# Gated cross-attention block: batches in quads, with the skip and the keys made by 64x64 tiles

## The edit

Work goes by quads of four batches. x is loaded twice: into `up` by halves of the partitions (batches 0 and 1 of a quad in partitions 0 to 63, batches 2 and 3 in 64 to 127), where it is normalized in place, and into `x_all` in the order of the results, for the residual. A pair t = 2q + p of scores is now made of batches 4q + p and 4q + 2 + p; a result u is made of batches 2u and 2u + 1. Skip and keys are products of 64x64 weights, four for a quad, each in a quarter of the array. Scores have four banks; the turned probabilities and the second layer share banks with the attention sums. Reciprocals, statistics and powers are made for two tiles at a time. The loads have a new order and all but the weights are on one queue, GpSimd scales four pairs of the first layer norm, the gates are spread by a product, and the orders of all engines in fill and tail are new.

```diff
-    score_w = sbuf("score_w", [P, P])
-    skip_w = sbuf("skip_w", [P, P])
+    score_w = sbuf("score_w", [P, C])
+    skip_w = sbuf("skip_w", [P, C])
-    ps_scores = [bank(f"ps_scores{b}", [P, NT, M]) for b in range(2)]
-    ps_probs_t = [bank(f"ps_probs_t{b}", [P, N]) for b in range(2)]
-    ps_attn = [bank(f"ps_attn{k}", [P, N]) for k in range(2)]
-    ps_ffn = [bank(f"ps_ffn{k}", [P, N]) for k in range(2)]
+    ps_scores = [[bank(f"ps_scores{k}{b}", [P, NT, M]) for b in range(2)] for k in range(2)]
+    ps_attn = [bank(f"ps_attn{r}", [P, N]) for r in range(2)]
+    ps_turned = bank("ps_turned", [P, N])
+    ps_ffn = bank("ps_ffn", [P, N])
+    def ffn_bank(u):
+        return late_ffn.get(u, ps_ffn if u % 2 == 0 else ps_attn[0])
+    def turned_bank(t, b):
+        if b == 0:
+            return ps_turned
+        return ps_ffn if t < 4 else ps_attn[1] if t not in LATE_TURNS else scores_flat[1][1]
...
 # SyncE: the loads
-            load_x(0)
-            load_x(1)
-            load_x(2)
-            sp.dma_start(signs_raw[:, :, :], ...)
-            for t in range(3, PAIRS):
-                load_x(t)
+            def load_x_quad(q):
+                for h, half in enumerate(halves):
+                    sp.dma_start(up[half, 2 * q:2 * q + 2, :], x_halves[h][:, q, :, :]).then_inc(x_loaded[q + 1], 16)
+            load_x(0)
+            load_x(1)
+            load_ctx(0)
+            load_x_quad(1)
+            (three loads of the gates)
+            load_ctx(1)
+            load_ctx(2)
+            load_x_quad(2)
+            load_x_quad(3)
+            load_residual(0)
+            load_residual(1)
+            sp.wait_ge(x_loaded[3], 32)
+            sp.dma_start(signs_raw[:, :, :], ...)
+            load_residual(2)
+            load_x_quad(4)
+            load_x_quad(5)
...
 # TensorE
-            def skip(t):
-                if t >= 2:
-                    pe.wait_ge(x1_ready, t - 1)
-                pe.matmul(ps_attn[t % 2][:, :], skip_w[:, :], up[:, t, :], start=True, stop=False,
-                          skip_group_check=True)
+            def skip(q):
+                if q == 0:
+                    pe.wait_ge(w_ready, 2)
+                    pe.wait_ge(vals_ready, len(VALUE_GROUPS))
+                else:
+                    pe.wait_ge(x1_ready, 2 * q)
+                if q >= 2:
+                    pe.wait_ge(probs_t_ready[1], 2 * q + (2 if 2 * q + 1 not in LATE_TURNS else 1))
+                if 2 <= q <= 5:
+                    pe.wait_ge(out_ready, 2 * q - 2)
+                for p in range(2):
+                    for r, rows in enumerate(halves):
+                        pe.matmul(ps_attn[r][halves[p], :], skip_w[rows, :], up[rows, 2 * q + p, :],
+                                  start=True, stop=False, skip_group_check=True)
-            for t in range(4, PAIRS):
-                scores(t)
-                values(t - 2)
-                ffn(t - 4)
-                turn_probs(t - 1, 0)
-                turn_probs(t - 1, 1)
-                skip(t)
+            for q in range(4, QUADS - 1):
+                v, f = q - 2, q - 3
+                scores(2 * q)
+                scores(2 * q + 1)
+                skip(v)
+                values(2 * v)
+                values(2 * v + 1)
+                turn_probs(2 * q - 2, 0)
+                ffn(2 * f, 0)
+                turn_probs(2 * q - 2, 1)
+                turn_probs(2 * q - 1, 0)
+                ffn(2 * f + 1, 0)
+                ffn(2 * f, 1)
+                ffn(2 * f + 1, 1)
+                turn_probs(2 * q - 1, 1)
...
 # VectorE
-            def invert(t, b):
-                dve.wait_ge(exp_ready, 2 * t + b + 1)
-                nc.vector.reciprocal(inv_sums[:, t, b, :], sums[:, t, b, :]).then_inc(inv_ready, 1)
+            def invert(t):
+                dve.wait_ge(exp_ready, 2 * t + 2)
+                nc.vector.reciprocal(inv_sums[:, t, :, :], sums[:, t, :, :]).then_inc(inv_ready, 1)
...
 # GpSimd
+            def normalize_first(t):
+                pool.wait_ge(first_rstd_ready, t + 1)
+                nc.gpsimd.tensor_scalar(up[:, t, :], up[:, t, :], first_minus_mean[:, t:t + 1], first_rstd[:, t:t + 1],
+                                        ALU.add, ALU.mult).then_inc(up_ready_of_pool, 1)
```

More of the change, by code:

```diff
@@ L116, in flamingo_gated_block @@
         vals_made = sem("vals_made")
-        first_keys_ready = sem("first_keys_ready")
-        keys_ready = sem("keys_ready")
+        keys_ready = [sem(f"keys_ready{p}") for p in range(2)]
         vals_ready = sem("vals_ready")
@@ L146, in flamingo_gated_block, with part_of, scales_x, round_columns @@
         block = stack.enter_context(nc.Block())
[L148 to L152, removed]
+        def part_of(parts, q):
+            return [first <= q < end for first, end in parts].index(True)
+        def scales_x(g):
+            return ALONE <= 2 * g + 2 < PAIRS
+        def round_columns(g):
+            return slice(0 if scales_x(g) else 2, 4)
+        def wait_for_up(engine, t):
+            if t in POOL_PAIRS:
+                engine.wait_ge(up_ready_of_pool, POOL_PAIRS.index(t) + 1)
+            else:
+                engine.wait_ge(up_ready, t + 1 - sum(p < t for p in POOL_PAIRS))
+        def store_last(engine, p):
+            engine.wait_ge(out_ready, LAST)
+            engine.dma_start(out_results[halves[p], LAST - 1, :], x_all[halves[p], LAST - 1, :]).then_inc(stored, 16)
+            for k, (cols, _) in enumerate(last_halves):
+                engine.wait_ge(out_ready, LAST + 1 + k)
+                engine.dma_start(out_results[halves[p], LAST, cols], x_all[halves[p], LAST, cols]).then_inc(stored, 16)
         @block.sync
@@ new lines, in _ @@
+            load_residual(2)
+            load_x_quad(4)
+            load_x_quad(5)
+            for v in range(QUADS - 2):
+                if v + 3 < QUADS:
+                    load_residual(v + 3)
+                if v + 6 < QUADS:
+                    load_x_quad(v + 6)
+                turn_hi(2 * v)
+                turn_hi(2 * v + 1)
+                turn_lo(2 * v)
+                turn_lo(2 * v + 1)
+                if v >= 1:
+                    store(v - 1)
+            turn_hi(LAST - 3)
@@ L210, in make_values @@
-            def make_values(k, held):
+                    pe.wait_ge(score_w_ready, 1)
+                else:
+                    for ready in keys_ready:
+                        pe.wait_ge(ready, k)
+                for s in range(2):
+                    for p, rows in enumerate(halves):
+                        mm = pe.matmul(ps_keys[p][halves[s], 0:(end - first) * M], score_w[rows, :],
+                                       ctx_in[rows, 2 * first + s:2 * end:2, :],
+                                       start=True, stop=True, skip_group_check=True)
@@ L211, in make_values @@
+                mm.then_inc(keys_made, 1)
+            def make_values(k):
                 first, end = VALUE_GROUPS[k]
-                pe.wait_ge(ctx_loaded[ctx_part(end - 1)], 16)
+                pe.wait_ge(ctx_loaded[part_of(CTX_PARTS, end - 1)], 16)
                 if k == 0:
                     pe.wait_ge(w_ready, 2)
-                else:
[L216 to L221, removed]
+                elif k == 1:
+                    pe.wait_ge(tanh_ready, 1)
+                    pe.wait_ge(scale_ready, 1)
+                else:
+                    pe.wait_ge(keys_ready[k - 2], len(KEY_GROUPS))
+                for i, u in enumerate(range(2 * first, 2 * end)):
+                    mm = pe.matmul(ps_values[k][:, i * P:(i + 1) * P], ctx_in[:, u, :], value_w[:, :],
+                                   start=True, stop=True)
@@ L250, in turn_probs, with values @@
                 for j in range(NT):
-                    mm = pe.transpose(ps_probs_t[b][:, j * P:(j + 1) * P], probs[:, t % 2, b, j, :], ident[:, :])
+                    mm = pe.transpose(held[:, j * P:(j + 1) * P], probs[:, t % 4, b, j, :], ident[:, :])
                 mm.then_inc(probs_turned, 1)
[L254 to L260, removed]
+            def values(u):
+                q, r = u // 2, u % 2
+                pe.wait_ge(probs_t_ready[r], 2 * q + 2)
+                for p, half in enumerate(halves):
+                    mm = pe.matmul(ps_attn[r][half, :], vals[:, u, half], probs_t[:, p, r, :],
@@ L320, in _ @@
-            keep_warm(2)
+            multiply_w()
+            keep_warm(1)
+            make_keys(0)
             scores(0)
+            turn_w()
+            spread_gates()
+            scores(1)
             make_keys(1)
-            make_values(0, ps_values)
-            skip(0)
-            scores(1)
+            make_values(0)
+            make_values(1)
             make_keys(2)
-            make_values(1, ps_values)
+            scores(2)
+            make_values(2)
+            make_values(3)
@@ L329, in _ @@
+            scores(3)
             turn_probs(0, 0)
             turn_probs(0, 1)
-            skip(1)
-            scores(2)
-            values(0)
```

(277 more changed lines are left out.)

576 lines of the change are left out of this document (301 added, 275 removed).

## The computation

```python
# x (32, 64, 512), ctx (32, 64, 128), W* (64, 64), kernel (512, 512) of 0 or 1; all float32
def xattn(up, ctx):                                   # up = layernorm(x)
    q = einsum('oc,bcn->bon', Wq, up)
    k = einsum('oc,bcm->bom', Wk, ctx)
    v = einsum('oc,bcm->bom', Wv, ctx)
    attention = softmax(einsum('bcn,bcm->bnm', q, k) / sqrt(64), axis=-1)
    return einsum('oc,bcn->bon', Wskip, up) + einsum('bnm,bcm->bcn', attention, v)

def ffn(y):                                           # y = layernorm(x)
    return scale * einsum('bsi,if->bsf', y, kernel * 2.0 - 1.0)

x = x + tanh(g_xattn) * xattn(layernorm(x), ctx)
x = x + tanh(g_ffn) * ffn(layernorm(x))
```

## Baseline

| | |
|---|---|
| median of 3 runs | 124.97 us (124.48 to 125.62) |
| profiled execution, its own time | 125.11 us |
| its span in the profile | 123.0 us |
| mean granted TensorE clock | 0.958 |
| TensorE busy | 108.9 us (89%) |
| VectorE busy | 90.1 us (73%) |
| GpSimd busy | 80.8 us (66%) |
| ScalarE busy | 72.8 us (59%) |
| HBM read and written | 5.60 MB, 4.19 MB |

### Its profile

One profiled execution on the slowest core, in us unless ns is written; L12 is line 12 of the kernel. 1 busy time (PEld: TensorE's weight loads), 2 busy tenths in 40 slices (PEclk: granted clock), 3 DMA queues, 4 the chain that ended last, 5 costly groups with the idle time before them and its releaser, 6 DMA issues. The chain is left out here.

```text
span 123.0 us, 2300 instructions
## 1 busy us (share of the span) xinstructions
PE 108.9 (89%) x696; PEld 63.3 (51%) x696; DVE 90.1 (73%) x236; ACT 72.8 (59%) x307; POOL 80.8 (66%) x94
## 2 busy tenths in 40 slices
PE   6423797699997999999999999999999999999991
PEld 6313675365464555645546455546464646443560
DVE  1360359957979798888897979797978876847962
ACT  0041026296685959675959595959595958981110
POOL 6312101981797978777979788797979798896100
PEclk9975569999999999999999999999999999999999
DMA  4859995000022224243342433425242425444134
GB/s 103 182 181 381 400 385 183 12 0 5 0 42 43 43 43 133 43 133 87 79 125 58 126 62 109 80 91 91 88 85 85 88 87 89 128 128 85 51 120 171
DMA packets 23163, 13.61 MB, mean 111 GB/s; under 512 B 16368, under 2 KB 19184, under 8 KB 23152
## 3 DMA queue, kind: packets, MB, share of 16 engines
q1 hardware_dynamic: 20512, 12.33, 35.4%
q10 hardware_dynamic: 2544, 1.15, 3.3%
q0 software_dynamic: 96, 0.00, 0.1%
HBM read 5.60 MB, written 4.19 MB: 80 GB/s over the span
## 5 line engine op out<-in xcount | busy, mean ns | idle before, releaser
L380 ACT ACTIVATE probs<-ps_scores,minus_max 128x128 f32<-128x128 f32 x128 | 44.8, 374 | 10.8 <-DVE minus_max L483 10.7
L615 POOL TENSOR_TENSOR probs<-probs,inv_sums 128x512 f32<-128x512 f32 x32 | 33.9, 1061 | 6.8 <-DVE inv_sums L488 6.8
L610 POOL TENSOR_TENSOR rstd<-var_eps,minus_half 128x2 f32<-128x2 f32 (+1 forms) x20 | 12.7, 636 | 22.8 <-DVE var_eps L473 22.8
L380 ACT ACTIVATION_READ_ACCUMULATOR probs<-ps_scores,minus_max 128x1 f32 x128 | 27.5, 215 | 0.0
L483 DVE TENSOR_REDUCE minus_max<-ps_scores 128x4 f32<-128x512 f32 x32 | 20.5, 682 | 4.9 <-PE ps_scores L234 4.9
L234 PEld LDWEIGHTS ps_scores<-keys,up 64*128 64x128 f32 x256 | 16.6, 196 | 14.3 <-issue 12.1
L234 PE MATMUL ps_scores<-keys,up 64*128 64x128 f32 x256 | 19.5, 294 | 2.4 <-ACT probs L380 2.4
L395 ACT ACTIVATE flat_hi<-x_normed 128x512 f16<-128x512 f32 x14 | 8.8, 630 | 17.9 <-POOL x_normed L624 17.9
L388 ACT ACTIVATE probs_t<-ps_probs_t 128x512 f32<-128x512 f32 x32 | 17.9, 631 | 0.9 <-PE ps_probs_t L251 0.9
L251 PEld LDWEIGHTS ps_probs_t<-ident,probs 128*128 128x128 f32 x128 | 14.9, 141 | 4.7 <-POOL probs L615 1.3
L260 PE MATMUL ps_attn<-probs_t,vals 128*64 128x512 f32 x64 | 17.3, 618 | 0.0
(11 more groups left out here) (56 smaller groups left out, 96.6 us busy)
## 6 DMA issues: line engine op xcount, KB each, us to landing
x_all<-in_x SPq DMA_DIRECT2D x16, 256.0 KB, 9.0
out<-x_all SPq DMA_DIRECT2D x15, 256.0 KB, 2.0
ctx_in<-in_ctx ACTq DMA_DIRECT2D x1, 768.0 KB, 11.0
signs_raw<-in_L_ffn_kernel SPq DMA_DIRECT2D x1, 256.0 KB, 9.5
out<-x_all SPq DMA_DIRECT2D x2, 128.0 KB, 1.7
turned_hi<-flat_hi SPq DMA_TRANSPOSE x14, 2.4
turned_lo<-flat_lo SPq DMA_TRANSPOSE x14, 2.4
ctx_in<-in_ctx ACTq DMA_DIRECT2D x1, 192.0 KB, 11.7
```

The source lines that it names most:

```text
L380: last = nc.scalar.activation(probs[:, t % 2, b, j, :], ps_scores[b][:, j, :], ACT.Exp, bias=minus_max[:, t, b, j:j + 1], accum_out=sums[: ...
L610: nc.gpsimd.tensor_tensor(rstd[:, g, cols], var_eps[:, g, cols], minus_half[:, cols], ALU.pow).then_inc(rstd_ready, 1)
L615: nc.gpsimd.tensor_tensor(probs[:, t % 2, b, :, :], probs[:, t % 2, b, :, :], inv_sums[:, t, b, :, None].broadcast_to([P, NT, M]), ALU.mul ...
```

## Measured

New time over old: 0.894, so faster.

The changed kernel takes 112.34 us (median of 4 executions, 111.01 to 113.32) against 125.3 us (124.48 to 125.65) of the kernel before, run beside it: a ratio of 0.894, 95% interval 0.884 to 0.904. Executions of one kernel lie up to 3% apart here (124.48 to 125.65 us above, 123.03 to 127.21 for the same kernel beside the first four experiments), so a difference of 1 us between two medians decides nothing.

The account below looks back on a forecast made before the run. TensorE was taken to set the time in the steady part. From 125.0 us, 6.4 for the skip and 2 for the fill came off and 1 for new waits was added: 117.6 us, range 112.5 to 122.5.

Parts of the forecast that it names:

- That the quarters run side by side: Skip, steady part: four 64x64 tiles overlap, about 1.1 us a quad in place of 1.90, 6.4 us saved over 16 pairs.
- That all other products stay as they are: TensorE's products other than the skip: all stay, so a pair's period falls only by the skip's 0.40 us, to 5.26.
- That the others can follow: Steady part: GpSimd and VectorE need at most 5.01 us a pair, so they can follow a period of 5.26.
- The fill, given 2 us: Fill: earlier context and doubled score banks, against x loaded twice and GpSimd scaling four pairs, save 2 us net.
- Why the context comes sooner: Fill: the context stands third in the queue, ahead of most of x; TensorE had waited 5.3 us for it.
- New waits, given 1 us: Within quads: four shared banks make TensorE wait for residuals and copies, 0.15 us in each of six quads, 1 us.
- The feared way to end slower: Quads: quarters do not overlap and shared banks cost 1 us in each of eight, 131 us; chance of slower 0.08.
- The tail, given nothing: Tail: its chain stays as long as it was, so no gain or loss was counted.

Follow-up runs that it names:

- the first four experiments: Changed kernel with half-array skip 117.26 us, context on ScalarE's queue 112.78, both 118.06; kernel before with context early on SyncE's queue 122.52.

## Afterwards

### Why the prediction was right in its direction and too small

**The main cause.** TensorE set the time before and after, and two things shortened what it does: the skip, a product half of whose weights were zeros, and the fill, which is all that lies ahead of the first product of the second layer. The skip in quarters of the array takes 1.02 us for a quad of four batches in place of 1.90. With the skip alone put back to half the array the kernel took 117.26 us in place of 112.54, so 4.7 us of the 13 are its. The fill gained 6.8 us beyond the skip by the traces: TensorE was idle for 5.2 us of it in place of 10.6, and busy for less time with the same work. With the scores held back in the fill as if there were one pair of score banks, the changed kernel took 128.69 us; but its orders were laid out for two pairs, so this is not what the banks are worth by themselves.

**That the quarters run side by side: right.** The prediction argued it from half tiles that already overlap, and put a quad's skip at 1.1 us and the gain at 6.4. The skip took 1.02 us, 0.88 less for a quad than the 1.90 of before, 7.0 over 8 quads. The Trainium skill, "TensorE: Matmul & The Clock Gate", Part 3 ("Packing small matmuls — row/col tiling"), says that small products placed in different tiles of the array run at the same time, and lists speedups for packing by rows, by columns and by both. The trace agrees, with eight records of 64x512 in 1.02 us where two of 128x512 took 0.95.

**That all other products stay as they are: missed.** Two things were put at nothing. The first is the keys, which the change also makes by 64x64 tiles: they took 3.1 us of TensorE's busy time in place of 5.6, all in the fill. No run put them back alone. The second is the order, which groups products of one tile form. Before, a pair had three changes between tile forms (64 rows by 128 columns for the scores, 128 by 64 for the values, 128 by 128 for the rest), six for two pairs; the changed kernel has four in a quad. With the skip at half width it has three, since skip and values then have the same form. The quad of that kernel took 10.92 us with 11.32 before, though its skips overlap no more than before: 0.40 us for three changes fewer, an estimate of 0.13 us each. The fill of the changed kernel gives nearly the same within one execution: values, turning and values again took 2.60 us (25.93 to 28.53), while two values and one turning took 2.36 in the loop (58.07 to 60.43), 0.24 for two changes fewer:

```profile
25.93 1.08 PE L389 MATMUL ps_attn<-probs_t,vals 128*64 128x512 f32 x4
26.94 0.66 PE L382 MATMUL ps_turned<-ident,probs 128*128 128x128 f32 x4
27.52 1.08 PE L389 MATMUL ps_attn<-probs_t,vals 128*64 128x512 f32 x4
28.53 0.66 PE L382 MATMUL ps_ffn<-ident,probs 128*128 128x128 f32 x4
```

The Trainium skill, "TensorEngine Tiling (Array Packing)", section "Tiling Modes", says that a change of tiling mode drains the engine; the traces fit that, though no run here isolates it. A run with the same products in another order was drowned by waits.

**That the others can follow: right.** From 50 to 60 us TensorE was busy for all 10.00 us, with 9.59 on GpSimd and 9.45 on VectorE, and no wait appears in the steady quads.

**The fill, given 2 us: this is the step that failed.** It gained 6.8 us beyond the skip's part. The prediction listed the context, the clock and the doubled score banks as causes and then netted them without a sum against the double load of x and GpSimd's added work. What its own rows gave: 5.3 us of waits for the context and 2.4 for exponentials, 1.6 of these in the fill. After the change both are gone, and the idle time up to the first product of the second layer is 5.4 us less. The rest, 1.4 us, is busy time, where the prediction left out the keys in quarters. The first scores stood at 14.70 us and the next at 20.59; after the change they start at 7.69 and 10.54. What was set against the gain cost less: HBM reads rose from 5.60 to 9.80 MB, and what shows of it all is 1.6 us of waits for normalized x in the fill, while VectorE was busy for 8.78 of 8.85 us. Of the causes, an early context alone was worth about 3 us in the old kernel by the traces (spans 119.7 and 123.0), and 1.8 to 3.6 by the times (medians of 122.52 and 126.13 us, fastest 121.23 and 123.03). The rest stays undivided: what the doubled banks would bring with the old orders, or the keys alone, wasn't tried.

**Why the context comes sooner: named wrongly.** The prediction laid it to the context's place in the queues. With the context back on ScalarE's queue the changed kernel took 112.78 us, no more than measurement noise above. In the kernel before, SyncE asked for a 256 KB pair of x every 0.43 us, and a 64 KB context on the other queue took 9.0 us to land. With x asked for by halves of 128 KB, one in 0.6 us, the same transfer took 3.5 us. So it was x, asked for on the other queue, that held the context; whether by the size of its requests or by their pace is not shown, as the halves change both.

**New waits, given 1 us: the size was near, the cause another.** The forecast was 0.15 us in each of six quads for the shared banks. One quad showed 0.25 us for them, before its skip, and the others none. The same quad showed 0.46 before its second scores, for normalized x. The feared way to end slower was real though: with the second layer's first part moved between the scores and one turning between the values, the kernel took 125.17 us, all of the gain lost, with 2.12 and 0.95 us of waits in a quad and a granted clock of 0.54 behind the first of them.

**The tail, given nothing: 2.0 us too kind.** From the start of the last values to the end it took 13.06 us in place of 11.06. One more group of four products of the second layer is left for it (0.9 us), and the way from TensorE's last product to the end is 0.8 us longer.

### What to carry to other kernels

If a block-diagonal weight wastes half the array, a layout in which two tiles' operands stand in both halves lets four quarter products take the time of one. Apply that to every product which the change touches when you add up, and look then at the order: products of one tile form side by side were cheaper here, by an estimate of 0.13 us for each change of form. Price the fill as idle time of the bounding engine up to a fixed milestone plus the work done ahead of it, and don't set a guess against it for added traffic. An early transfer can be late because of what another queue has asked for: look at the large requests before moving the small one.

### What the hardware showed that was not expected

A moved order cost more than its waits. With the second layer's first part between the scores, TensorE was busy for 2.88 us from 60 to 65, and in the 3 us behind that the granted clock was 0.54 of full speed, so that a skip of 1.02 us took 1.92. The same is seen in the fill with the scores held to one pair of banks, where the clock of 34 to 37 us was 0.60 after a stretch (30 to 34 us) in which TensorE was busy for 1.18 of 4 us:

```profile
30.00:34.00 4.00, 1.18 (x12) 1.21 (x14) 0.72 (x3) 2.68 (x12) 3.82 (x7) 0.88 0.12 35
34.00:37.00 3.00, 3.00 (x18) 0.98 (x17) 1.53 (x4) 1.46 (x8) 0.00 (x0) 0.60 0.00 0
```

The record of the clock is not always to be trusted by itself. In the changed kernel run again it is 1.00 from 10 to 20 us, yet the second scores (10.53 us) took 2.08 us there, as in the profiled execution where it is 0.78, and the same product took 1.16 from 18.34 us on.

And a transfer of 64 KB took 3.5 or 9.0 us by what another queue asked for.
